# Ten tiles in the split form, the low part of unit (1,3) on GpSimd, and the layer-0 product with its base rows in PSUM

## The edit

All ten tiles of the second half of the units are now split in full. ScalarE copies each block's base rows from SBUF to the PSUM banks that held a layer-0 product, and the layer-0 product becomes one instruction of the same form as the layer-1 products, with one input in SBUF and one in PSUM. The low part of (0,0) grows to 2048 columns on VectorE; the low part of (1,3), 2048 columns, goes to GpSimd, which no longer makes 512 columns of (0,0). In the head the loads are put in another order, the layer-0 work of block 0 begins with single tiles, its stacked products come last, and block 1 accumulates its layer 0 in the other accumulator.

```diff
+COPY_BASE_AT = 3
-SPLIT_COLS = {(0, 0): 3 * BANK, (1, 0): 4 * BANK, (1, 1): 4 * BANK, (1, 2): 4 * BANK, (1, 3): 7 * BANK // 2}
+SPLIT_COLS = {(0, 0): 4 * BANK, (1, 0): 4 * BANK, (1, 1): 4 * BANK, (1, 2): 4 * BANK, (1, 3): 4 * BANK}
...
-        far_prod = spare[:, :, :].rearrange("p h n -> p (h n)")
+        near_base = spare[:, :, :].rearrange("p h n -> p (h n)").rearrange("p (t n) -> p t n", t=1)
...
+        def layer0_acc(c):
+            return out1[1] if c == 0 else out0
...
             store(0, None)
             load_base(0, None)
-            load_rots(0, None)
+            load_rot(0, 0, 0, first_loaded)
+            load_rot(0, 0, 1, head_loaded[0])
             load_turn(0, None)
+            load_rot(0, 0, 2, tail_loaded[0])
+            load_rot(0, 0, 3, tail_loaded[0])
             store(1, None)
             load_rots(1, None)
+            load_base(1, None)
             load_turn(1, None)
             copy_stack(0, None)
-            load_base(1, None)
             store(2, None)
...
-            def low0(k, slot, sslot):
-
-                pool.wait_ge(hi0_ready, k + 1)
-                nc.gpsimd.tensor_tensor(prod_lo[slot][:, N:N + BANK], split_prod[sslot][:, 1, 0:BANK],
-                                        prod_hi[slot][:, N:N + BANK].bitcast(fp32),
-                                        ALU.subtract).then_inc(lo0_ready, 1)
+            def low3(k, slot, sslot):
+
+                c = slice(0, SPLIT_COLS[(1, NHT - 1)])
+                pool.wait_ge(hi_ready, unit_index(k + 1, 0))
+                nc.gpsimd.tensor_tensor(prod_lo[slot][:, c], split_prod[sslot].rearrange("p t n -> p (t n)")[:, c],
+                                        prod_hi[slot][:, c].bitcast(fp32), ALU.subtract).then_inc(low3_ready, 1)
...
             def step(c, j):
-                if c + 1 < NB:
-                    low0(at(c + 1, j), *slots(c, L0_POS))
+                if 0 < c < NB - 1:
+                    low3(at(c, j) - 1, *slots(c - 1, US - 1))
...
-                a = nc.vector.tensor_tensor(whole_prod[slot], rot[r][:, 0:2, :],
-                                            base[:, 0:1, :].to_broadcast([P, 2, N]), ALU.mult)
...
-                nc.vector.tensor_tensor(split_prod[sslot][:, 1, :], rot[r][:, 3, :], base[:, 0, :], ALU.mult)
-                nc.vector.tensor_tensor(far_prod, rot[r][:, 2, :], base[:, 0, :], ALU.mult).then_inc(prod_ready, 1)
+                product(slot, sslot, near_base, rot[r])
...
-                    if before:
+                    if before and (pos > 0 or order is LAST_STEP):
                         low_part(index - 1, before[1], before[2], before[0])
...
-                split_part((0, 0), 0, 0, 0, out0, 0)
+                split_part((0, 0), 0, 0, 0, out0, lo_ready, 1, last=False)
+                turn_pairs(0, out0, start=False, stop=True)
...
+            def copy_base(k):
+
+                act.wait_ge(base_loaded, (k + 1) * 16)
+                wait(act, prod_ready, unit_index(k - 2, L0_POS) + 1)
+                nc.scalar.copy(near_base[:, 0, :], base[:, 0, :]).then_inc(base_copied, 1)
...
+                    if pos == COPY_BASE_AT and c + 2 < NB:
+                        copy_base(at(c + 2, j))
+                    if pos == 0 and c == 0:
+                        pool0(0, 0, 0, BS, out0)
```

More of the change, by code:

```diff
@@ L76, in nth_of, with lows @@
     return c // ring + 1 if j is None else j * (BODY // ring) + (c // ring + 1)
+def lows(k, pos, last=False):
+    return 4 * k + pos + (3 if last else 2)
 def slots(c, pos):
@@ L191, in build_tower @@
         base_loaded = sem("base_loaded")
+        base_copied = sem("base_copied")
+        first_loaded = sem("first_loaded")
         head_loaded = [sem(f"head_loaded{b}") for b in range(ROTS)]
@@ L205, in build_tower @@
         lo_ready = sem("lo_ready")
-        hi0_ready = sem("hi0_ready")
-        lo0_ready = sem("lo0_ready")
+        low3_ready = sem("low3_ready")
         prod_used = sem("prod_used")
@@ L273, in load_turn, with load_rot @@
                              xs[k, HALFTURN:F, :].rearrange("m (c n) -> (m c) n", n=CN)).then_inc(turn_loaded[b], 16)
-            def load_rot(k, r, t, loaded):
+            def load_rot(k, r, t, done):
                 first = xs[k, R * t:F, :]
                 src = bass.AP(tensor=first.tensor, offset=first.offset, ap=[[N, F], [N, R], [1, N]])
-                sp.dma_start(rot[r][:, t, :], src).then_inc(loaded[r], 16)
+                sp.dma_start(rot[r][:, t, :], src).then_inc(done, 16)
             def load_base(c, j):
                 k, b, nth = at(c, j), c % 2, nth_of(c, j, 2)
-                done = 1 if j is None and c == 1 else unit_index(k - 2, L0_POS) + 1
-                work_out(sp, done, nth * 32)
-                wait(sp, prod_ready, done)
+                work_out(sp, k - 1, nth * 32)
+                if j is None and c == 1:
+                    sp.wait_ge(prod_ready, 1)
+                elif not (j is None and c == 0):
+                    sp.wait_ge(base_copied, k - 1)
                 sp.wait_ge(store_done[b], nth * 32)
@@ L296, in load_rots @@
                 sp.wait_ge(store_done[b], nth * 32)
[L297 to L300, removed]
+                for t in range(NT):
+                    load_rot(k, r, t, (head_loaded, tail_loaded)[t // 2][r])
             def spread_hidden(c, j):
@@ L418, in _ @@
             gather(2, None)
-            low0(0, 0, 0)
             gather(3, None)
             def step(c, j):
-                if c + 1 < NB:
-                    low0(at(c + 1, j), *slots(c, L0_POS))
+                if 0 < c < NB - 1:
+                    low3(at(c, j) - 1, *slots(c - 1, US - 1))
                 if c + 4 < NB:
@@ L449, in low_turn, with room, product @@
                                         ALU.subtract).then_inc(turn_lo_ready, 1)
[L451 to L458, removed]
+            def room(k, pos, last):
+                wait(dve, whole_used, unit_index(k, pos) - RING + 1)
+                if pos < 2:
+                    wait(dve, lo_ready, lows(k - 1, pos + 2))
+                elif pos > 2:
+                    wait(dve, lo_ready, lows(k, pos - 3, last))
+                elif last:
+                    wait(dve, lo_ready, lows(k, -1, last))
+                else:
+                    wait(dve, low3_ready, k)
+            def product(slot, sslot, factor, tiles):
                 whole, split = whole_prod[slot], split_prod[sslot]
@@ L465, in product, with layer0_of_block0 @@
                                         ALU.mult).then_inc(prod_ready, 1)
-            def layer0_product(index, slot, sslot, c, j):
-                k, r, nth = at(c, j), c % ROTS, nth_of(c, j, ROTS)
-                room(index)
-                dve.wait_ge(base_loaded, (k + 1) * 16)
-                dve.wait_ge(head_loaded[r], nth * HEAD_DMAS * 16)
-                a = nc.vector.tensor_tensor(whole_prod[slot], rot[r][:, 0:2, :],
-                                            base[:, 0:1, :].to_broadcast([P, 2, N]), ALU.mult)
-                if isinstance(index, int) and index == 0:
-                    a.then_inc(opening_ready, 1)
+            def layer0_of_block0():
+                dve.wait_ge(base_loaded, 16)
+                for t, loaded in ((0, first_loaded), (1, head_loaded[0])):
+                    dve.wait_ge(loaded, 16)
+                    nc.vector.tensor_tensor(whole_prod[0][:, t, :], rot[0][:, t, :], base[:, 0, :],
+                                            ALU.mult).then_inc(opening_ready, 1)
+                make_turn(0, None)
+                dve.wait_ge(tail_loaded[0], TAIL_DMAS * 16)
+                nc.vector.tensor_tensor(split_prod[0], rot[0][:, 2:4, :], base[:, 0:1, :].to_broadcast([P, 2, N]),
+                                        ALU.mult).then_inc(prod_ready, 1)
@@ L477, in layer0_product @@
+            def layer0_product(slot, sslot, c, j):
+                k, r, nth = at(c, j), c % ROTS, nth_of(c, j, ROTS)
+                dve.wait_ge(base_copied, k)
+                dve.wait_ge(head_loaded[r], nth * HEAD_DMAS * 16 - (16 if r == 0 else 0))
                 dve.wait_ge(tail_loaded[r], nth * TAIL_DMAS * 16)
-                nc.vector.tensor_tensor(split_prod[sslot][:, 1, :], rot[r][:, 3, :], base[:, 0, :], ALU.mult)
-                nc.vector.tensor_tensor(far_prod, rot[r][:, 2, :], base[:, 0, :], ALU.mult).then_inc(prod_ready, 1)
+                product(slot, sslot, near_base, rot[r])
@@ L481, in low_part @@
             def low_part(index, slot, sslot, x):
+                c = slice(0, SPLIT_COLS[x])
                 dve.wait_ge(hi_ready, index + 1)
[L484 to L488, removed]
                 nc.vector.tensor_tensor(prod_lo[slot][:, c], split_prod[sslot].rearrange("p t n -> p (t n)")[:, c],
@@ L512, in _ @@
                                     w1_hi[:, :, :, :].bitcast(fp32), ALU.subtract).then_inc(w1_ready, 1)
-            layer0_product(0, 0, 0, 0, None)
-            make_turn(0, None)
+            layer0_of_block0()
+            low_turn(0, None)
```

(76 more changed lines are left out.)

## The program it belongs to

```python
def _cin_layer(h, x0, W, b):
    z = jnp.einsum('bhd,bmd->bhmd', h, x0).reshape(bsz, H * M, d)
    out = jnp.einsum('bcd,oc->bod', z, W) + b[None, :, None]
    return jax.nn.relu(out)
out0 = _cin_layer(inputs, inputs, W0, b0)        # 32 x 32 pairs, 128 outputs
next_hidden = out0[:, :64, :]
direct0 = out0[:, 64:, :]
direct1 = _cin_layer(next_hidden, inputs, W1, b1) # 64 x 32 pairs, 128 outputs
z = jnp.sum(jnp.concatenate([direct0, direct1], axis=1), axis=-1)
h = jnp.concatenate([z, dense_ctx], axis=1)
h = jnp.maximum(h @ W_top1 + b_top1, 0.0)
h = jnp.maximum(h @ W_top2 + b_top2, 0.0)
y = h @ W_top3
```

## Baseline

| what | before |
|---|---|
| median of the runs | 2123.04 us |
| profiled execution, its own time | 2123.47 us |
| its span in the profile | 2121.7 us |
| TensorE (PE) busy | 2081.0 us, 98% |
| VectorE (DVE) busy | 2048.3 us, 97% |
| ScalarE (ACT) busy | 1357.7 us, 64% |
| GpSimd (POOL) busy | 1168.1 us, 55% |
| granted clock of TensorE, mean | 0.997 |
| mean of one layer-1 product (L463), VectorE | 4427 ns |
| mean of one full low part, 2048 columns (L489), VectorE | 2293 ns |
| mean of one low part of (1,3), 1792 columns (L489), VectorE | 2029 ns |
| mean of one low part of (0,0), 1024 columns (L485), VectorE | 1229 ns |
| mean of the three layer-0 products (L473, L478, L479), VectorE | 2294, 1228, 1235 ns |

### Profiler output for the unedited kernel

How to read it: one execution, slowest core, us unless ns; L and a number is a source line. 1 busy time by engine, 2 the same in 40 slices (tenths; PEclk the granted TensorE clock), 3 DMA queues, 4 the chain that set the end, 5 groups by cost and what they waited for, 6 DMA issues and landing times.

```text
span 2121.7 us, 24999 instructions
## 1 busy us (share of the span) xinstructions
PE 2081.0 (98%) x6664; PEld 1240.8 (58%) x6664; DVE 2048.3 (97%) x908; ACT 1357.7 (64%) x4753; POOL 1168.1 (55%) x389
## 2 busy tenths in 40 slices
PE   2999999999999999999999999999999999999999
PEld 1566566566566566566556556556556556665654
DVE  3999999999999999999999999999999999999992
ACT  2567666667666666666666666666667667667664
POOL 4555755655655745745754755655655745755210
PEclk8999999999999999999999999999999999999999
DMA  6787677677677677677677677676676676676640
GB/s 191 188 198 166 167 187 160 166 188 156 169 188 154 170 188 156 169 187 156 170 188 155 169 190 151 172 190 149 174 189 149 173 190 150 172 192 150 162 93 1
DMA packets 165076, 351.80 MB, mean 166 GB/s; under 512 B 24737, under 2 KB 86433, under 8 KB 164866
## 3 DMA queue, kind: packets, MB, share of 16 engines
q1 hardware_dynamic: 156802, 342.61, 68.1%
q0 software_dynamic: 8192, 8.40, 1.5%
HBM read 187.34 MB, written 12.59 MB: 94 GB/s over the span
## 4 chain that ended last, share of the span: by engine, by line
PE 98%; DMA 1%; ACT 0%; SPq 0%; DVE 0%; POOL 0%; issue 0%; POOLq 0%
PE out L565 95%; PE out L629 1%; PE out L676 1%; DMA rot<-xs 0%; DMA stack<-turn_lo 0%; ACT out L746 0%; PE out L665 0%; PE out L679 0%; PE out L658 0%; PE spare L665 0%; PE spare L658 0%; POOL gathered L402 0%; DMA gathered<-table,idx_now 0%; DMA row_of_field<-field_row 0%; DMA xs<-gathered 0%
## 5 line engine op out<-in xcount | busy, mean ns | idle before, releaser
L565 PE MATMUL out<-prods,w_sb 128*128 128x512 f32 (+1 forms) x2816 | 1240.0, 585 | 24.0 <-DVE prods L473 23.9
L463 DVE TENSOR_TENSOR prods<-rot,hid 128x4096 f32<-128x4096 f32 x256 | 1133.3, 4427 | 8.3 <-DMA hid<-act 8.3
L565 PEld LDWEIGHTS out<-prods,w_sb 128*128 128x128 f32 x2816 | 530.5, 190 | 583.9 <-issue 547.9
L722 ACT CAST prod_hi<-prods 128x2048 fp32r<-128x2048 f32 (+1 forms) x256 | 472.7, 1846 | 600.6 <-PE out L565 595.7
L402 POOL DMA_INDIRECT gathered<-table,idx_now x256 | 778.7, 3042 | 69.0 <-issue 68.7
L410 POOL TENSOR_TENSOR prod_lo<-prods,prod_hi 128x512 fp32r<-128x512 f32 x64 | 372.9, 5827 | 781.7 <-ACT prod_hi L718 781.7
L489 DVE TENSOR_TENSOR prod_lo<-prods,prod_hi 128x2048 fp32r<-128x2048 f32 (+1 forms) x256 | 569.8, 2226 | 0.0
L565 PE MATMUL out<-prod_hi,w_hi 128*128 128x512 f32 (+1 forms) x1216 | 495.0, 484 | 0.0
L565 PE MATMUL out<-prod_lo,w_hi 128*128 128x512 f32 (+1 forms) x1216 | 380.8, 390 | 0.0
L565 PE MATMUL out<-prod_hi,w_lo 128*128 128x512 f32 (+1 forms) x1216 | 379.7, 389 | 0.0
L565 PEld LDWEIGHTS out<-prod_hi,w_hi 128*128 128x128 f32 x1216 | 225.4, 189 | 136.3 <-issue 106.9
(11 more groups left out here) (46 smaller groups left out, 367.8 us busy)
## 6 DMA issues: line engine op xcount, KB each, us to landing
rot<-xs SPq DMA_DIRECT2D x256, 512.0 KB, 6.4
hid<-act SPq DMA_DIRECT2D x128, 512.0 KB, 7.9
hid<-act SPq DMA_DIRECT2D x256, 256.0 KB, 7.7
base<-xs SPq DMA_DIRECT2D x64, 512.0 KB, 6.6
xs<-gathered SPq DMA_DIRECT2D x64, 128.0 KB, 6.1
stack<-turn_hi SPq DMA_DIRECT2D x128, 64.0 KB, 2.5
stack<-turn_lo SPq DMA_DIRECT2D x128, 64.0 KB, 2.5
gathered<-table,idx_now POOLq DMA_INDIRECT x256, 6.3
```

Source lines behind the costliest of these rows:

```text
L463: nc.vector.tensor_tensor(out_ap, tiles[:, :, :].rearrange("p (a t) n -> p a t n", a=2), factor.to_broadcast([P, NT, N]).rearrange("p (a t ...
L565: return nc.tensor.matmul(acc[:, at_col:at_col + z.shape[-1]], w, z, start=start, stop=stop)
L722: nc.scalar.copy(prod_hi[slot][:, c], split_prod[sslot].rearrange("p t n -> p (t n)")[:, c]).then_inc(hi_ready, 1)
```

## Measured

Change in run time: +0.42%.

The changed kernel took 2132.73 us (median of 5 runs, 2131.8 to 2134.54) against 2123.04 us: a ratio of 1.0042, with a 95% interval of 1.0031 to 1.0054. It is slower by 0.4%.

A forecast was written before the change was run, and what follows sets the result against it. The prediction took TensorE to bound at 31.66 us a step against 31.89: 0.23 us saved over some 62 steps, 14 us, plus about 1 us at most in the head. It expected 2107 us, range 2098 to 2120.

The forecast's parts named there:

- TensorE's five units and stacked products would need 31.66 us: TensorE in a steady step: five full units of 6.24 us plus stacked products of about 0.46 us, against 31.89 us before.
- VectorE would have spare time and TensorE would bind: Steady step: VectorE would need about 30.9 us, so TensorE would bind with 0.7 us to spare.
- the terms of that sum: VectorE's step: (1,3) low part saves about 1.95 us, (0,0) adds about 1.05, layer-0 products go from 4.55 to 4.35.
- GpSimd's low part of 2048 columns would take 4.5 to 5.1 us: In a step, GpSimd would overrun the layer-0 product's window of about 4.35 us, making VectorE wait some 0.5 us.
- The way to a slower end that was named: GpSimd takes 6 us or more or misses its window; VectorE's stall exceeds spare time by 0.7 us; about 2150 us; slower 0.11.
- ScalarE gets about 1 us more and has room: ScalarE in a step: about 1 us of added work was claimed to fit.
- the longer low part of (0,0), 1.05 us: VectorE's low part of (0,0) in a step: claimed to grow by about 1.05 us.

## Review

### Why the prediction was wrong

The main cause of the measured outcome is the last slot of ScalarE in a step, its work between one release by TensorE and the next, here the one of unit (1,3). With ten full split tiles it holds a high part of 1.90 us and twelve slices of pooling, 6.1 us from the start of the one (1004.91) to the end of the last (1011.02). TensorE's slot has shrunk, and TensorE is ready for the stacked products, two small matmuls that open the next layer-0 accumulation, at 1010.62. They have to wait for that pooling, which reads the same banks: their load of weights stands idle for 0.52 us, of which 0.33 us show in the step, 31.98 us where TensorE's own work needs 31.65. A second, smaller loss comes at the end of each pass of the loop, where ScalarE stops for 4.2 to 4.9 us; eight such ends cost 7.0 us. With five of the pooling slices moved to an earlier slot, and nothing else changed, the kernel took 2108.29 us against 2132.73 (0.9922 and 1.0042 of the kernel before), every step was 31.64 to 31.66 us, and the loop ends cost nothing.

Point by point:

- TensorE's five units and stacked products would need 31.66 us: right. It measured 31.65 us once the pooling was out of the way.
- VectorE would have spare time and TensorE would bind: the first half held. Without the time in which GpSimd held it, VectorE's step is 30.9 us, as forecast (the terms of that sum add up to 30.8), and in a steady step of the changed kernel TensorE waits for none of its products. But what bound was TensorE with a wait for ScalarE in it; only with the pooling moved is the step TensorE's own.
- GpSimd's low part of 2048 columns would take 4.5 to 5.1 us and would run beside the layer-0 product that reads PSUM: right. It took 4.60 us in the steps, and the product beside it was not stretched (4.41 us). VectorE was then held for 1.1 us and not 0.5 (the small multiplication behind took 1.39 us against 0.28 in the head), because the low part began 1 us into the product. The hold took up just the spare time, 31.98 less 30.9.
- The way to a slower end that was named, GpSimd holding VectorE too long, did not happen, though the list of VectorE's instructions, without a gap, looks like it. With the pooling moved the small multiplication still took 1.05 us, GpSimd's part was as long as it was, and the loss was gone.
- "ScalarE gets about 1 us more and has room" is the step that failed. ScalarE's busy time grew by 1.4 us a step, and over a whole step there is room for that (68% busy). The copy of the base rows, the largest part of it, is no cause: with the copy cut to 64 columns the kernel took 2135.6 us. What had no room was one slot. Before, ScalarE's pooling in it ended 0.29 us ahead of the load of the stacked products. Its 0.21 us more and TensorE's 0.43 us less follow from the diff, and neither was set against those 0.29 us.
- The loop ends were not thought of at all. With a body of 18 steps in place of 6, two long steps were left that cost 2.3 us together, where eight had cost 7.0, with the steady step unchanged at 31.95 to 31.99 us. The stop itself is not new. The forecast counted the longer low part of (0,0), 1.05 us, in VectorE's sum; at a loop end it stands between ScalarE's late high part and the product that TensorE needs next. That product ended 0.5 us before TensorE came for it, and now ends 0.6 us after. This is read from the traces and was not tried by itself. With an eighth of unit (1,3) left unsplit, ScalarE's slot fitted again and the steady step was 31.73 us, but the loop ends still cost 14 us and the kernel took 2124.94 us.

With the pooling moved the kernel came within 2 us of the forecast of 2107 us. The loss is therefore no necessary price of the split tiles or of GpSimd; it goes away when the pooling is placed elsewhere.

### What to carry to other kernels

When a change shortens a slot of the engine that binds, look up in that very slot what every other engine has to finish by its end, and set the new lengths against each other; a share of busy time over a step hides a full slot beside empty ones. A stop that comes once in a pass of a loop is hidden as long as the chain of work behind it has time to spare; before adding work to that chain, measure how much is left there, not only in a steady step. An engine without idle time in its list is no proof that it binds: remove the suspected wait of another and see whether the step falls.

### What the runs showed of the hardware

GpSimd's subtraction of 512 columns took 1.27 us in the head, 1792 columns took 4.06 us (with an eighth of unit (1,3) unsplit) and 2048 took 4.60 us in the steps, about 2.2 ns for each further column. It ran beside VectorE's product with one input in PSUM without stretching it, while the next VectorE operation with two inputs in SBUF (0.28 us in the head) took 1.39 us and ended within 0.15 us of GpSimd. The Trainium skill says in "SBUF — State Buffer", section "Who interferes with whom", that a VectorE instruction with at most one SBUF input, outside the modes that use two ports, does not contend with GpSimd, and that one with two does against a GpSimd instruction that reads SBUF; this trace agrees, with 4.41 us for the first and 1.39 us for the second.

ScalarE's stop at a loop end was not expected: 2.5 to 6.3 us from its last pooling copy to its next instruction, in all kernels with a body of six steps (4.4 to 5.1 us in the kernel before), named "issue" in most rows. With a body of 18 steps there were two stops, of 2.8 us, in place of eight. What makes them was not tested.
